# Moving VectorE's cast of the row maxima later in the issue order of a fused attention and mixture-of-experts kernel

### What is the reference?

```python
Q = layernorm(x) @ wq.T + bq;  K = ctx @ wk.T + bk;  V = ctx @ wv.T + bv   # 16 heads of 8
probs = softmax(causal(Q @ K.T / sqrt(8)))
x = x + (probs @ V) @ wo.T + bo
xf = layernorm(x)
scores = sigmoid(xf @ gate_w + bias);  top_scores, top_idx = top_k(scores, 2)
w = top_scores / (sum(top_scores) + 1e-6)            # scattered to the 8 experts
combined = sum_e w_e * 0.1 * (gelu(xf @ up_w[e] + up_b[e]) @ down_w[e] + down_b[e])
shared = (gelu(xf @ sw_up + sb_up) @ sw_down + sb_down) * 0.1
out = shared + combined
x = x + out / (max(abs(out), axis=-1) + 1e-6)
```

### What was edited?

The nominal time of stage `nm` moves from .20 to .43 of a slot, in the last slot of its group, for the 15 groups before the last one. `nm` is a stage of VectorE alone. In VectorE's order it then stands behind `norm` (.41), `x1` (.42) and the second layer norm's `nb2` (.43, put on the list earlier) of that slot, where it stood ahead of all three. The transposition `nmT` on PE stays at .84, and `nmTs` on VectorE at .88.

```diff
         if n < NG - 1:
-            at(o + 3 + .20, "nm", n)
+            at(o + 3 + .43, "nm", n)
             at(o + 3 + .84, "nmT", n)
             at(o + 3 + .88, "nmTs", n)
         else:
```

### Where does the old version spend its time?

One profiled execution on the slowest core, in us unless ns is written; L12 is line 12 of the kernel. 1 busy time (PEld: TensorE's weight loads), 2 busy tenths in 40 slices (PEclk: granted clock), 3 DMA queues, 4 the chain that ended last, 5 costly groups with the idle time before them and its releaser, 6 DMA issues.

```text
span 837.8 us, 21662 instructions
## 1 busy us (share of the span) xinstructions
PE 747.3 (89%) x6977; PEld 509.8 (61%) x6977; DVE 646.0 (77%) x1774; ACT 636.4 (76%) x1185; POOL 540.3 (64%) x634
## 2 busy tenths in 40 slices
PE   5799899988999899997788779999999999969994
PEld 2345455545554555554446557788888888867773
DVE  5767778889788887867747786877787778767897
ACT  3588888877878887886579958888888888869630
POOL 6576765889878798776657772266566656654630
PEclk9999999999999999998998989999999999999997
DMA  4552543452212223221101145577677788782973
GB/s 129 178 186 69 195 139 114 142 154 63 84 59 80 77 66 87 63 72 48 32 4 60 56 162 187 207 260 255 235 249 263 271 282 283 272 285 81 285 228 101
DMA packets 100934, 126.97 MB, mean 152 GB/s; under 512 B 20919, under 2 KB 82039, under 8 KB 94807
## 3 DMA queue, kind: packets, MB, share of 16 engines
q1 hardware_dynamic: 92183, 107.08, 39.9%
q0 software_dynamic: 8640, 18.50, 6.3%
HBM read 77.84 MB, written 39.64 MB: 140 GB/s over the span
## 4 chain that ended last, share of the span: by engine, by line
PE 56%; DVE 15%; ACT 10%; issue 8%; POOL 6%; SPq 2%; DMA 2%; DVEq 0%; ACTq 0%; POOLq 0%
PE bank L1385 5%; PE bank L1373 5%; PE bank L1459 4%; PE bank L1461 4%; PE bank L1460 4%; PE bank L1448 4%; PE bank L1449 4%; PE bank L1450 4%; ACT prob L781 3%; DVE nm L853 3%; PE bank L1369 2%; POOL xs_scratch L1227 2%; PE bank L1353 2%; POOL y_scratch L1234 2%; PE bank L1467 2%
## 5 line engine op out<-in xcount | busy, mean ns | idle before, releaser
L781 ACT ACTIVATE prob<-bank,padb,sc 120x512 f32<-120x512 f32 x256 | 178.1, 776 | 70.3 <-PE bank L1373 70.2
L1234 POOL DMA_INDIRECT y_scratch<-yo,ti x142 | 140.9, 992 | 120.8 <-DVE yo L1135 88.8
L1212 POOL TENSOR_SCALAR_AFFINE_SELECT prob<-prob 120x512 f32<-120x512 f32 x256 | 159.7, 634 | 69.6 <-ACT prob L781 64.3
L853 DVE TENSOR_REDUCE nm<-bank 128x4 f32<-128x480 f32 x256 | 150.1, 648 | 46.4 <-PE bank L1353 46.3
L1112 DVE TENSOR_TENSOR gl<-gf,gh 128x512 fp32r<-128x512 f32 (+1 forms) x220 | 143.2, 655 | 46.8 <-ACT gh L829 45.9
L1227 POOL DMA_INDIRECT xs_scratch<-x2r,idx x128 | 129.5, 1011 | 33.5 <-issue 32.7
L829 ACT ACTIVATE gh<-gf 128x512 fp32r<-128x512 f32 (+1 forms) x220 | 132.5, 602 | 5.1
L823 ACT ACTIVATE gf<-bank,wt 128x512 f32<-128x512 f32 (+1 forms) x156 | 99.7, 639 | 5.1 <-DVE gl L1112 4.8
L1373 PE MATMUL bank<-qblk,kT 32*120 32x512 f32 x512 | 74.4, 622 | 0.0
L1385 PE MATMUL bank<-prob,vm 120*32 120x128 f32 x2048 | 71.0, 281 | 2.7 <-ACT vm L750 1.6
L1385 PEld LDWEIGHTS bank<-prob,vm 120*32 120x32 f32 x2048 | 53.4, 112 | 29.0 <-issue 15.4
(11 more groups left out here) (202 smaller groups left out, 1655.3 us busy)
## 6 DMA issues: line engine op xcount, KB each, us to landing
wt<-w_scratch SPq DMA_DIRECT2D x39, 1032.0 KB, 5.2
xt<-xs_scratch SPq DMA_DIRECT2D x32, 280.0 KB, 4.9
w_scratch<-x2t SPq DMA_DIRECT2D x8, 1024.0 KB, 5.2
wt<-y_scratch SPq DMA_DIRECT2D x28, 256.0 KB, 4.9
xs_scratch<-padc SPq DMA_DIRECT2D x15, 280.0 KB, 2.7
x<-in_x SPq DMA_DIRECT2D x16, 256.0 KB, 3.1
qblk<-qT SPq DMA_DIRECT2D x64, 64.0 KB, 2.4
x_scratch<-x SPq DMA_DIRECT2D x16, 256.0 KB, 2.4
```

What stands on the lines that cost most here:

```text
L781: e.activation(prob[u % NP][0:LK, :], banks[bi][0:LK, :], ACT.Exp, scale=sc[0:LK, 0:1], bias=padb[0:LK, t:t + 1]).then_inc(a_ex, 1)
L853: e.tensor_reduce(nm[:, g, i // 2, :], bk[:, 0:480].rearrange("p (j k) -> p j k", j=4), AX.X, ALU.max, negate=True).then_inc(v_mx, 1)
L1212: e.affine_select(out=pv, in_=pv, compare_op=ALU.is_ge, fill=0.0, base=0, pattern=[[0, 4], [1, 128]], channel_multiplier=-1).then_inc(p_cu ...
L1234: e.indirect_dma_start(y_dram, bass.IndirectOffsetOnAxis(ap=ti_[r % NWS][:, c:c + 1], axis=0), yo_[r % NYO][:, c, :], None).then_inc(d_y[r ...
```

### How fast was the old version?

| | before |
|---|---|
| median of 3 runs | 839.53 us |
| profiled execution, its own time | 839.53 us |
| its span in the profile | 837.8 us |
| PE busy | 747.3 us (89%) |
| VectorE (DVE) busy | 646.0 us (77%) |
| ScalarE (ACT) busy | 636.4 us (76%) |
| GpSimd (POOL) busy | 540.3 us (64%) |
| share of the chain that ended last: PE, DVE, ACT, issue | 56%, 15%, 10%, 8% |
| mean granted TensorE clock | 0.976 |

### Faster or slower?

The edit cost 1.0% of the run time.

| | before | after |
|---|---|---|
| median of 7 runs | 841.39 us | 850.70 us |
| lowest, highest | 839.08, 844.82 | 844.22, 852.16 |
| ratio to before, 95% interval | | 1.0104 (1.0069 to 1.0140) |
| profiled execution, its own time | 839.53 us | 850.22 us |
| its span in the profile | 837.8 us | 848.5 us |

A forecast was written before the change was run, and what follows sets the result against it. It took PE as the busiest engine, VectorE following; half of 15 PE waits of 0.35 us (2.6 us), less some 0.6 us for the earlier norm, added 2 us to 839.5, giving 841.5 us, range 837.5 to 847.0.

The forecast's parts named there:

- the maxima would be split too late: VectorE's cast and subtraction: maxima split only from 234.96 to about 235.44, while PE transposed them at 235.09.
- 0.6 us for `norm`: Gain given back in the sum: norm's output ready some 0.4 us earlier, its transposition gaining at most 0.15 us.
- a PE wait of 0.35 us for the usual group: PE, working in order, stands still about 0.35 us ahead of the next batch's scores, in 15 groups.
- up to 0.85 us more: Extra delay where nb2 takes 1.18 us instead of 0.33, or waits for GpSimd's power.
- kept the cast and subtraction behind it at 0.48 us: On VectorE, cast and subtraction moved behind nb2 run from 234.96 to about 235.44; before, they took 0.48 us.
- half of the waits would be taken up again: VectorE reduces the next maxima later than their scores are there; half of 15 times 0.35 us lasts, 2.6 us.
- Its strongest way to be slower: nb2 slow or late in most groups, nothing taken up: 15 times 0.85 us, 12.8 us, for 852 us.
- its 2 us: Net loss for the whole kernel: 2.6 us of lasting PE delay less some 0.6 us for the earlier norm.

### Why was the prediction wrong?

The main cause of the measured outcome, 1.04% slower (850.70 against 841.39 us), is that the cast and subtraction of the maxima came to stand behind nb2 (the small step of the second layer norm, which waits for a power from GpSimd) on VectorE, in a stretch in which GpSimd runs four causal selects of 2.4 us together. VectorE's three small instructions then take 2.43 us in place of the 0.6 us that they take without full selects beside them, and PE, which needs their result for its next instruction, waits up to 2.3 or 2.9 us and afterwards mostly runs at the lower clock for some microseconds. With the cast one place ahead of nb2, and still behind the attention's normalisation and residual (norm and x1), the kernel took 842.45 us against 843.22 us before. With the selects of those slots cut to 8 queries of 128, the changed order and the old one took 837.22 and 837.37 us: the order costs nothing measurable there.

Point by point:

- The forecast said that the maxima would be split too late and that PE would stand still ahead of their transposition. That was right: PE waited there 18.8 us in place of 2.4 us.
- It gave back only 0.6 us for `norm`, which comes 0.4 us earlier. Nothing speaks against that: with the cast behind norm and x1 alone the time was that of before within 0.3%, too coarse to show 0.6 us.
- It took a PE wait of 0.35 us for the usual group, read from a slot in which nb2 took 0.33 us. In that group and in one other PE did wait 0.32 us after the change. But in a second kind of slot, in every other group from the middle of the attention on, GpSimd's selects follow directly on its power, and nb2 runs beside them. Before the change nb2 took 1.18 us there, and PE did not wait for it. The forecast saw that length and allowed up to 0.85 us more for such a slot, 1.2 us in all, but put nothing of it into its sum. Measured was a wait of 2.32 us in each of four groups.
- This is the step that failed: the forecast let nb2 alone be slow and kept the cast and subtraction behind it at 0.48 us. The slowness belongs to the stretch with the selects and not to nb2: the cast and subtraction moved into it and went from 0.21 and 0.23 us to 0.71 and 0.58 us. It also took slow nb2 and late power as one delay or the other, where both came in one slot (0.47 us of waiting for the power, then 1.18 us). With small selects and the same late power PE waited 0.44 us in that slot, so 1.88 us of the 2.32 us are the stretching.
- So the sum of PE's waits was mis-sized: 15 times 0.35 us is 5.3 us, and 16.4 us were measured.
- It said that half of the waits would be taken up again. The last row maximum came 10.3 us later, which is 63% of 16.4 us, but that holds the clock's part too. The clock is a term that the forecast did not have. Between 183 and 378 us the granted clock fell to 1.2 GHz six times, four of them right behind a wait of 1.7 or 2.3 us, and in that part of the kernel before it never fell; behind one such wait the scores took 1.93 us. With PE kept busy by useless products in the six longest waits, the same scores took 1.03 us, the clock fell once, and the kernel took 846.13 us against 843.22 us before, a loss of 0.34% in place of 1.04%.
- Its strongest way to be slower, 852 us, held unlikely, lies near the 850.7 us that were measured, and names the right things: nb2 slow or late. That the number fits is luck. It took 0.85 us in all 15 groups, where six groups had 1.7 to 2.9 us and the clock added its part; and it left out the 0.35 us to which the 0.85 us were to be added, with which its own terms give 18 us.
- Some of the miss is the starting point: the forecast added its 2 us to 839.5 us, the median of 3 runs, and 7 runs gave 841.39 us.

GpSimd's power standing behind its two scatters (indirect stores) is a second condition. With the power moved ahead of them nb2 was done early, and the kernel took 846.99 us, 0.57% above before (0.37% to 0.76%): the subtraction alone then ran beside the selects and took 2.18 us. The late power does not cost anything measurable without the full selects: with small ones it was as late as ever (0.47 us of waiting), and the changed order took as long as the old one.

The Trainium skill, in "SBUF — State Buffer", section "SBUF: two separate sides", says that VectorE and GpSimd share a port pair under an exclusive lock, which a VectorE instruction with two SBUF inputs contends for against a GpSimd instruction that reads SBUF. The traces agree that there is contention for the subtraction and nb2, both with two inputs in SBUF: 2.18 and 1.18 us beside the selects, 0.23 and 0.17 us beside small ones. On its order they differ from that section, by which whichever starts first has the pair for its whole instruction: the subtraction of 2.18 us started 0.27 us ahead of the selects by the trace and was held through the row of four, though GpSimd's times in a profile are rough. VectorE's row maxima, which read the scores from PSUM, take 0.64 to 0.66 us everywhere. That the port is what holds the small instructions is argued from this and not shown; that they are long beside full selects and short beside small ones is shown. On the clock the Trainium skill, in "TensorE: Matmul & The Clock Gate", section "What's actually happening", says that recent activity of PE is what holds the full rate; the run with PE kept busy agrees (1.00 in place of 0.57 in the 4 us behind one wait).

What stays open is how the loss divides exactly between the wait and the clock, since the two intervals leave the clock's 0.70 points uncertain by 0.43; why the clock fell twice where PE had not waited for the maxima, and did not fall behind one of the waits of 2.3 us; and why small selects gain 0.6% in either order. A kernel that let PE go on with the next scores while the cast is late was meant to show what the wait in order costs. It took 874.99 us, with 20.0 us of new waits of PE for the bank of the transposed maxima, and does not answer that.

### What carries over to other kernels?

Before a small VectorE instruction with SBUF operands is moved, look at what GpSimd does at its new place. An instruction that is slow there, and that nobody waits for, can mark a stretch in which its new neighbour will be slow too, and another engine may wait for that one. Keep what another engine needs next ahead of anything that waits for GpSimd. And count a wait of PE of about 2 us with the clock that it may lose behind it: its length alone is not its price.

### What did the runs show of the hardware?

- A VectorE instruction can be held through several GpSimd instructions in a row: the subtraction of 0.23 us took 2.18 us beside four selects of together 2.39 us, about 0.6 us each, and nb2 took up to 2.35 us. In the kernel before, the same small step of the first layer norm (128x4, 0.16 us otherwise) took 4.24 us once, beside two GpSimd products of 1.28 and 1.25 us and the selects behind them.
- The cast, with one input in SBUF and a bf16 output, was held as well (0.71 us beside the selects, 0.20 us otherwise).
- VectorE's reductions from PSUM were not held: 0.64 to 0.66 us in all 256.
- Single PE waits of 1.7 to 2.3 us in work that otherwise keeps PE busy were followed by 1.2 GHz in four cases of five after the change; with GpSimd's power earlier, waits of 1.8 us were in two of three. The 2.4 us of the first group, at 31 us, were not.
- Useless work paid: eight products of 128x512 in bf16, 1.89 us of PE, in each of four waits, with 6 and 10 in two more, made the changed kernel faster: a loss of 0.34% against the kernel before, in place of 1.04%.
